# Gates and routing factors applied per expert block, and expert rows added to the output by accumulating scatters

**Trace summary.** One profiled execution on the slowest core, in us unless ns is written; L12 is line 12 of the kernel. 1 busy time (PEld: TensorE's weight loads), 2 busy tenths in 40 slices (PEclk: granted clock), 3 DMA queues, 4 the chain that ended last, 5 costly groups with the idle time before them and its releaser, 6 DMA issues. The chain is left out here.

```text
span 1530.9 us, 32046 instructions
## 1 busy us (share of the span) xinstructions
PE 1325.0 (87%) x12328; PEld 882.7 (58%) x12328; DVE 1000.0 (65%) x1776; ACT 989.5 (65%) x1143; POOL 631.4 (41%) x657
## 2 busy tenths in 40 slices
PE   5668999999999999999513999999999999999940
PEld 2423344444444443334313888888888888888830
DVE  5856566666666664222385787777777877877738
ACT  2566887777787778998013667666666666676632
POOL 3644567777777773111324123223222233232124
PEclk9779999999999999999555999999999999999975
DMA  3100000000000000000246456657667566567436
GB/s 109 64 7 8 8 22 22 25 29 29 28 27 29 25 22 22 22 25 23 64 135 220 161 219 235 245 195 248 229 211 252 209 227 253 192 241 238 132 127 223
DMA packets 108950, 183.80 MB, mean 120 GB/s; under 512 B 7732, under 2 KB 82484, under 8 KB 108856
## 3 DMA queue, kind: packets, MB, share of 16 engines
q1 hardware_dynamic: 101368, 162.05, 30.6%
q0 software_dynamic: 7488, 20.46, 4.2%
HBM read 159.66 MB, written 22.82 MB: 119 GB/s over the span
## 5 line engine op out<-in xcount | busy, mean ns | idle before, releaser
L384 ACT ACTIVATE EX<-psS 128x1024 f32<-128x1024 f32 x512 | 502.3, 1025 | 124.7 <-PE psS L763 121.1
L1437 PE MATMUL psG<-xh,wh 128*128 128x256 f16 x1248 | 342.3, 274 | 3.4 <-issue 2.0
L1437 PE MATMUL psG<-xh,wl 128*128 128x256 f16 x1248 | 342.3, 274 | 0.0
L1437 PE MATMUL psG<-xl,wh 128*128 128x256 f16 x1248 | 342.3, 274 | 0.0
L791 PE MATMUL psO<-EX,V 128*17 128x256 f32 x4096 | 273.5, 385 | 0.0
L1318 DVE SCALAR_TENSOR_TENSOR wl<-wf,wh 128x2048 f16<-128x2048 f32 x117 | 266.8, 2281 | 0.0
L1110 ACT ACTIVATE wh<-wf 128x2048 f16<-128x2048 f32 x117 | 223.6, 1912 | 0.0
L1131 ACT ACTIVATE sg<-psG 128x512 f32<-128x512 f32 x156 | 93.2, 597 | 177.2 <-PE psG L1437 177.2
L763 PE MATMUL psS<-QT,KT 64*128 64x512 f16 x1024 | 195.0, 390 | 12.9 <-ACT EX L384 5.9
L1172 POOL TENSOR_TENSOR gate<-cnt 128x1 f32<-128x1 f32 x39 | 9.5, 244 | 408.8 <-DVE come L1359 399.4
L1421 PE MATMUL psY<-wh,hh 128*128 128x256 f16 x624 | 170.9, 274 | 2.3 <-issue 2.3
(11 more groups left out here) (195 smaller groups left out, 1897.2 us busy)
## 6 DMA issues: line engine op xcount, KB each, us to landing
wf<-w SPq DMA_DIRECT2D x117, 1024.0 KB, 8.3
wf<-ys_dram SPq DMA_DIRECT2D x16, 512.0 KB, 5.9
xA<-x SPq DMA_DIRECT2D x32, 128.0 KB, 2.1
xC<-x SPq DMA_DIRECT2D x32, 128.0 KB, 2.3
x_dram<-x SPq DMA_DIRECT2D x32, 128.0 KB, 1.7
h_dram<-h SPq DMA_DIRECT2D x32, 128.0 KB, 1.7
X<-x_dram SPq DMA_DIRECT2D x1, 4096.0 KB, 15.0
y<-X SPq DMA_DIRECT2D x8, 512.0 KB, 3.1
```

The costliest lines, as they stand in the source:

```text
L384: nc.scalar.activation(EX[:, n % EXN, :], psS[n % 2][:].rearrange("p h q -> p (h q)"), ACT.Exp, scale=SCALE).then_inc(b_exp, 1)
L1437: mm = nc.tensor.matmul(psG[p % 2][:, g, n, :], (wh, wl)[a][:, u, n, k * F + f * P:k * F + (f + 1) * P], (xh, xl)[b][:, u, k, :], start=(k ...
```

**Timings so far.**

| what | value |
|---|---|
| time, median of 3 runs | 1530.9 us (1529.7 to 1531.96) |
| time of the profiled execution | 1532.69 us |
| span of the profiled execution | 1530.9 us |
| PE busy | 1325.0 us, 87% |
| DVE busy | 1000.0 us, 65% |
| ACT busy | 989.5 us, 65% |
| POOL busy | 631.4 us, 41% |
| DMA share of 16 engines, 900 to 1440 us | hardware queue 54.8%, software queue 10.1% |
| PE busy between 1475 and 1531 us | 0.00 us |

**Task.**

```python
mod = (_silu(L0_c) @ L0_wmod).reshape(L0_c.shape[0], 6, 1, -1)
sa, ca, ga, sb, cb, gb = (mod[:, 0], mod[:, 1], mod[:, 2], mod[:, 3], mod[:, 4], mod[:, 5])
ga = (2 * (ga >= 0) - 1) * jnp.maximum(jnp.abs(ga), 0.25)
gb = (2 * (gb >= 0) - 1) * jnp.maximum(jnp.abs(gb), 0.25)
h = _layernorm(x, axis=-1) * (1 + ca) + sa
x = x + ga * attention(h, qkv_w, qkv_b, out_w, out_b)
h = _layernorm(x, axis=-1) * (1 + cb) + sb
logits = h @ gate_w
mult, sel = _sparse_mixer_routing(logits)      # two experts and two factors for each token
w = jnp.sum(mult[:, :, None] * (sel[:, :, None] == jnp.arange(E)[None, None, :]), axis=1)
y = jax.nn.silu(jnp.einsum('th,ehf->etf', h, w1)) * jnp.einsum('th,ehf->etf', h, w3)
out = jnp.einsum('etf,efh,te->th', y, w2, w)
return x + gb * out
```

**Modification.** The attention stage writes x1 straight into the output. `mod_dram` rows of gb are spread to `gb_dram`, one row for each token (four DMAs of 1 MB, DRAM to DRAM), and the factors, divided by the weight scale 64, go to `mult_dram`. In the expert stage GpSimd gathers, for block i-1 in its body i, the factor of each row (4 bytes) and the gate row of each row (1 KB), in four more indirect DMAs. ScalarE applies the factor as it empties PSUM (two activations where there was one), GpSimd multiplies by the gate rows, and the scatter adds into the output (`compute_op=ALU.add`), with a wait for the landing of the scatter before it; padding rows are dropped by the bounds check. The order in GpSimd's body is now factors(i-1), scatter(i-2), gather(i+2). The end stage, `X1`, `gbB` and `ys_dram` are gone. In attention, the five steps that turn modulation rows into gates (VectorE) move from the third start step into the first body, and `gates()` moves from body 2 to body 3; the reloads of x for tiles 5 to 9 are issued ahead of the wait for the modulation rows. The core of the diff:

```diff
-    x1_dram = nc.dram_tensor("x1_dram", (B * S, D), F32, kind="Internal").ap()
     h2_dram = nc.dram_tensor("h2_dram", (B * S, D), F32, kind="Internal").ap()
-
-    ys_dram = nc.dram_tensor("ys_dram", (2 * B * S + BLOCKS * ROWS, D), F32, kind="Internal").ap()
+    gb_dram = nc.dram_tensor("gb_dram", (B * S, D), F32, kind="Internal").ap()
+    mult_dram = nc.dram_tensor("mult_dram", (2 * B * S, 1), F32, kind="Internal").ap()
+
+    out_rows = out.rearrange("b s d -> (b s) d")
...
+            x1_v = out_rows.rearrange("(g p) d -> p g d", p=P)
             h2_v = h2_dram.rearrange("(g p) d -> p g d", p=P)
             for w in ALL:
+                if 1 <= w.b <= B:
+                    sp.dma_start(gb_dram[(w.b - 1) * S:w.b * S, :], m6[0, w.b - 1, GB:GB + 1, :].to_broadcast([S, D])).then_inc(gb_st, 16)
...
+            def mod_gates(k):
+
+                dve.wait_ge(mod_ready, k + 1)
                 m4 = mod.rearrange("b (s d) -> b s d", s=4)
-                nc.vector.tensor_scalar(sgn, m4[:, 0::3, :], 0.0, 2.0, ALU.is_ge, ALU.mult).then_inc(mod_ready, 1)
-                nc.vector.tensor_scalar(m4[:, CB - GA, :], m4[:, CB - GA, :], 1.0, None, ALU.add)
-                dve.wait_ge(mod_ready, 2)
-                nc.vector.tensor_scalar(sgn, sgn, -1.0, None, ALU.add).then_inc(mod_ready, 1)
-                dve.wait_ge(mod_ready, 3)
-                nc.vector.tensor_tensor(m4[:, 0::3, :], m4[:, 0::3, :], sgn, ALU.mult).then_inc(mod_ready, 1)
-                dve.wait_ge(mod_ready, 4)
-                nc.vector.tensor_scalar(m4[:, 0::3, :], m4[:, 0::3, :], 0.25, None, ALU.max).then_inc(mod_ready, 1)
-                dve.wait_ge(mod_ready, 5)
-                nc.vector.tensor_tensor(m4[:, 0::3, :], m4[:, 0::3, :], sgn, ALU.mult).then_inc(mod_ready, 1)
+                if k == 0:
+                    ins = nc.vector.tensor_scalar(sgn, m4[:, 0::3, :], 0.0, 2.0, ALU.is_ge, ALU.mult)
+                elif k == 1:
+                    nc.vector.tensor_scalar(m4[:, CB - GA, :], m4[:, CB - GA, :], 1.0, None, ALU.add)
+                    ins = nc.vector.tensor_scalar(sgn, sgn, -1.0, None, ALU.add)
+                elif k == 3:
+                    ins = nc.vector.tensor_scalar(m4[:, 0::3, :], m4[:, 0::3, :], 0.25, None, ALU.max)
+                else:
+                    ins = nc.vector.tensor_tensor(m4[:, 0::3, :], m4[:, 0::3, :], sgn, ALU.mult)
+                ins.then_inc(mod_ready, 1)
...
+                if w.b == 0:
+                    mod_gates(0)
...
-            sp.dma_start(X1[:], rows(x1_dram)).then_inc(s_x1, 16)
             blocks(sp, body)
-            y_v = ys_dram[0:2 * B * S, :].rearrange("(n g p) d -> p n g d", n=2, p=P)
-            out_v = rows(out.rearrange("b s d -> (b s) d"))
-
-            def load(g):
-                for n in range(2):
-                    sp.dma_start(ya[:, g % YB, n, :, :], y_v[:, n, g * END:(g + 1) * END, :]).then_inc(f_y[g % YB], 16)
-
-
-            sp.wait_ge(s_ys[0], 32 * (BLOCKS // 2 + 1))
-            sp.wait_ge(s_ys[1], 32 * (BLOCKS // 2))
-            for g in range(YB):
-                load(g)
-            for g in range(ENDS):
-                sp.wait_ge(f_x, g + 1)
-                sp.dma_start(out_v[:, g * END:(g + 1) * END, :], X1[:, g * END:(g + 1) * END, :]).then_inc(s_out, 16)
-                if g + YB < ENDS:
-                    load(g + YB)
-            sp.wait_ge(s_out, 16 * ENDS)
...
+                act.wait_ge(s_mr[v], 16 * RC * (b // 2) + 16 * RC)
                 if reused(b, 2):
-                    act.wait_ge(s_ys[v], 32 * (b // 2))
-                nc.scalar.activation(yr[:, v, :, :], psY[v][:], ACT.Copy, scale=1.0 / WS).then_inc(m_y, 1)
+                    act.wait_ge(s_ys[v], 16 * RC * (b // 2))
+                for r in range(RC):
+                    ins = nc.scalar.activation(yr[:, v, r, :], psY[v][:, r, :], ACT.Copy, scale=mrow[:, v, r:r + 1])
+                ins.then_inc(m_y, 1)
...
-            act.wait_ge(r_mult, 1)
-            for g in range(ENDS):
-                act.wait_ge(f_y[g % YB], 32 * (g // YB + 1))
-                for t in range(END):
-                    y = ya[:, g % YB, 0, t, :]
-                    ins = nc.scalar.activation(y, y, ACT.Copy, scale=mult[:, 0, g * END + t:g * END + t + 1])
-                ins.then_inc(f_first, 1)
...
+            def factors(v, b):
+                pool.wait_ge(l_of, b + 1)
+                if reused(b, 2):
+                    pool.wait_ge(m_y, b + 1)
+                pool.wait_ge(gate_mr, b + 1)
+                nc.gpsimd.tensor_tensor(gate[:, 2 + v:3 + v], cnt[:, 0:1], cnt[:, 0:1], ALU.add).then_inc(gate_mr, 1)
+                for r in range(RC):
+                    nc.gpsimd.indirect_dma_start(mrow[:, v, r:r + 1], None, mult_dram,
+                                                 bass.IndirectOffsetOnAxis(ap=of[:, v, 1, r:r + 1], axis=0)).then_inc(s_mr[v], 16)
+                    nc.gpsimd.indirect_dma_start(gr[:, v, r, :], None, gb_dram,
+                                                 bass.IndirectOffsetOnAxis(ap=of[:, v, 0, r:r + 1], axis=0)).then_inc(s_gr[v], 16)
+
+
+
+            def scatter(v, b):
+                pool.wait_ge(l_go, b + 1)
+                pool.wait_ge(m_y, b + 3)
+                pool.wait_ge(s_gr[v], 16 * RC * (b // 2) + 16 * RC)
+                nc.gpsimd.tensor_tensor(yr[:, v, :, :], yr[:, v, :, :], gr[:, v, :, :], ALU.mult).then_inc(m_yg, 1)
+                pool.wait_ge(m_yg, b + 1)
+                if reused(b, 1):
+                    pool.wait_ge(s_ys[1 - v], 16 * RC * ((b + v) // 2))
+                pool.wait_ge(gate_out, b + 1)
+                nc.gpsimd.tensor_tensor(gate[:, 4 + v:5 + v], cnt[:, 0:1], cnt[:, 0:1], ALU.add).then_inc(gate_out, 1)
+                for r in range(RC):
+                    nc.gpsimd.indirect_dma_start(out_rows, bass.IndirectOffsetOnAxis(ap=go[:, v, r:r + 1], axis=0),
+                                                 yr[:, v, r, :], None, bounds_check=B * S - 1, oob_is_err=False,
+                                                 compute_op=ALU.add).then_inc(s_ys[v], 16)
+
+            pool.wait_ge(s_in, 48)
             gather(0, 0)
             gather(1, 1)
-
-            def scatter(v, b):
-
-                pool.wait_ge(l_go, b + 1)
-                pool.wait_ge(m_y, b + 3)
-                pool.wait_ge(gate_out, b + 1)
-                nc.gpsimd.tensor_tensor(gate[:, 2 + v:3 + v], cnt[:, 0:1], cnt[:, 0:1], ALU.add).then_inc(gate_out, 1)
-                for r in range(RC):
-                    nc.gpsimd.indirect_dma_start(ys_dram, bass.IndirectOffsetOnAxis(ap=go[:, v, r:r + 1], axis=0),
-                                                 yr[:, v, r, :], None).then_inc(s_ys[v], 16)
+            pool.wait_ge(r_mult, 1)
+            nc.gpsimd.dma_start(mult_dram.rearrange("(p n) a -> p (n a)", p=P), mult[:].rearrange("p n t -> p (n t)")).then_inc(s_mult, 16)
 
             def body(u, i, more):
+                if reused(i, 1):
+                    if isinstance(i, int) and i == 1:
+                        pool.wait_ge(s_mult, 16)
+                    factors(1 - u, i - 1)
+                if reused(i, 2):
+                    scatter(u, i - 2)
                 if ahead(i, 2):
                     gather(u, i + 2)
-                if reused(i, 2):
-                    scatter(u, i - 2)
             blocks(pool, body)
+            factors((BLOCKS - 1) % 2, BLOCKS - 1)
             for b in (BLOCKS - 2, BLOCKS - 1):
                 scatter(b % 2, b)
-            for g in range(ENDS):
-                x = X1[:, g * END:(g + 1) * END, :]
-                pool.wait_ge(s_x1, 16)
-                pool.wait_ge(f_gate, g + 1)
-                nc.gpsimd.tensor_tensor(x, x, ya[:, g % YB, 0, :, :], ALU.add).then_inc(f_x, 1)
+            for v in range(2):
+                pool.wait_ge(s_ys[v], 16 * RC * ((BLOCKS + 1 - v) // 2))
...
+                    if p == 0 and reused(i, 1):
+                        of_list(1 - u, i - 1)
...
-            dve.wait_ge(r_mult, 1)
-            for g in range(ENDS):
-                acc = ya[:, g % YB, 0, :, :]
-                dve.wait_ge(f_first, g + 1)
-                for t in range(END):
-                    ins = nc.vector.scalar_tensor_tensor(out=acc[:, t, :], in0=ya[:, g % YB, 1, t, :],
-                                                         scalar=mult[:, 1, g * END + t:g * END + t + 1], in1=acc[:, t, :],
-                                                         op0=ALU.mult, op1=ALU.add)
-                ins.then_inc(f_both, 1)
-                dve.wait_ge(f_both, g + 1)
-                gb = gbB[:, g * END // TPB, :].rearrange("p (a d) -> p a d", a=1).to_broadcast([P, END, D])
```

More of the change, by code:

```diff
@@ L49 @@
 ROUND = 1.5 * 2.0 ** 23
-END = 4
-ENDS = NT // END
-YB = 4
 WS = 64.0
@@ L58, in adaln, with attention @@
     mod_dram = nc.dram_tensor("mod_dram", (B, 6 * D), F32, kind="Internal").ap()
-    x1_dram = nc.dram_tensor("x1_dram", (B * S, D), F32, kind="Internal").ap()
```

(109 more changed lines are left out.)

1 line of the change is left out of this document (removed).

**After the run.** The changed kernel took 1590.7 us, the median of 4 runs (1589.5 to 1592.0); the kernel before, on the same chip, took 1530.3 us. The ratio is 1.04, 95% interval 1.0384 to 1.0415: slower by 60 us. The profiled execution after has a span of 1587.5 us.

A forecast was written before the change was run, and what follows sets the result against it. The prediction took TensorE in the expert blocks, and an end stage in which TensorE does nothing, to bound the kernel. Sum: 1530.9 - 45 (end) - 2 (start) + 1 (steady state) = about 1485 us, 80% between 1474 and 1508.

The forecast's parts named there:

- The end: Stage after the last down product: 63.0 us would shrink to about 18 us, saving 45 us.
- The start: Start stage before attention: moving VectorE's gate steps into the first body, hidden behind the exponentials, would save 2 us.
- The steady state: Expert blocks of 16.16 us: 7 us of added GpSimd work fits 10.9 us idle; 1 us lost in all.
- a small slack: Expert blocks: the row gather lands 22 us after the block's start, where TensorE wants it at 24.
- the way to the other side: Expert blocks: slower scatters or extra gathers make the row gather late, giving 1533 us or more; chance of slower 0.07.
- the late gather: Expert blocks: row gather landing after 24 us in every block; each 1.3 us late costs about 48 us over 37 blocks.
- The durations: GpSimd in the blocks: each indirect DMA occupies it about 1.0 us plus 0.3 us of issue, four about 5.2 us.
- The scatter: GpSimd in the blocks: priced like any indirect DMA at about 1.0 us; accumulating scatters taking longer was named a danger.
- The DMA traffic: Expert blocks: extra DMA load of the accumulating writes, counted together with slips at 1 us.
- the gate multiplication: GpSimd in each block: 128x512 takes half of the 2.4 us of a 128x1024 addition, counted as 1.2 us.

**Why the prediction was wrong.**

**The main cause.** The change put the gather of the next rows last in GpSimd's body, behind four more indirect DMAs, a multiplication and slower scatters, and each indirect DMA that starts while VectorE runs an instruction with two SBUF inputs is held until that instruction ends (gathers took 2.46 to 2.79 us in the median under the weight remainders, and 0.95 to 0.99 beside an idle VectorE). TensorE then waited 67.3 us for gathered rows, and for the same matmuls it was busy 30.7 us longer, at a granted clock of 0.95 instead of 0.99 in the blocks: nearly all of the 98.9 us that the 39 blocks grew. With nothing changed but VectorE's 2.28 us weight remainders (what float16 leaves of the weights) cut to one column, the same kernel took 1495.1 us instead of 1590.7; with those remainders in four pieces, the same work, it took 1528.8; with only the gather put back to the front of the body, 1539.7.

**The end.** I said that 63 us behind the last product would shrink to 18 and save 45. The 18 was nearly right (19.3 measured from the product's start), the 63 was not. I took the row "1467.07 0.86 PE psY" of the chain of waits for the last product, but the chain leaves TensorE there for other engines, and TensorE's last down product started at 1473.6 us. The stage was 57.3 us long and 38.0 were saved. The chain says what the end waited for, not when an engine stopped.

**The start.** I counted 2 us for the gate steps of the modulation moved into the first attention body. Alone, that part of the change took 4 us off (1527.4 against 1531.4 us). The size was small by half. That part also moved the reading of the gates one body later and issued reloads of x earlier, so it is not shown that the gate steps made the gain.

**The steady state, the step that failed.** I counted 7 us of added work for GpSimd in each block, against 10.9 us of idle time, put the landing of the row gather 22 us behind the block's start with TensorE wanting it at 24, and allowed 1 us for all blocks together. It cost 98.9, or 2.5 in each: 1.7 of waiting for rows, and most of the rest the lower clock, which the sum had at nothing. That there is only a small slack was right (with the remainders cut short TensorE still waited 4.9 us for rows, in five waits), and so was the way to the other side: I named the late gather and priced it at 1.3 us per block, for 1533 us, with a chance of 0.07. Both inputs to it were too low, because I took GpSimd's durations to be the same whatever VectorE does beside it:

- The durations. I priced each DMA with the 1.0 us of the kernel before. There, all but one of the 134 between 900 and 1440 us had started when VectorE was idle, in an instruction with a PSUM input, or at the start of a 0.68 us one. Spread over the whole block they meet the 2.28 us remainders. In the same window the changed kernel's scatters, gate-row, row and factor gathers took 123.9 + 92.4 + 80.3 + 68.4 = 365.0 us. At the means of the kernel whose remainders were cut to one column (56 x 1.600 + 58 x 0.953 + 57 x 1.007 + 58 x 0.959) they would have taken 257.9, so the holds were 107.1 us over 29 blocks, 3.7 us in each. The one-column addition ahead of the row gather was held too: 1.68 us on average, against 0.79 with the remainders cut short and 0.19 in the kernel before.
- The scatter. One that adds into the output occupies GpSimd for 1.57 to 1.62 us where a plain one takes 1.01 to 1.03; two of them are 1.2 us in each block. Alone this is not the cause: with plain scatters the kernel still took 1592.4 us, since half of them then started under a remainder and waited out what they had saved.

The Trainium skill states the rule behind the holds, in "SBUF — State Buffer", section "SBUF: two separate sides": VectorE and GpSimd share one pair of SBUF ports, held for a whole instruction by whichever starts first, and a VectorE instruction with two SBUF inputs takes it against a GpSimd one that reads SBUF. The runs here agree in both directions: indirect DMAs took up to 3.5 us under the weight remainders and their usual time under VectorE's instructions that read PSUM, and, with the row gather in front, a VectorE instruction of 0.68 us with two SBUF inputs took 1.76 beside the multiplication. I worked from durations alone and never laid the two engines' timelines side by side.

**The DMA traffic**, which I had listed as a danger, was none: the row gather took 6.0 us from issue to landing, against 6.7 before, and with the remainders cut short the blocks took 641.5 us, against 640.2 before the change, at a DMA share of 0.73 instead of 0.61.

**What the gate multiplication costs** I had put at 1.2 us of GpSimd's idle time. That is its duration, but its price can be far higher: with the gather in front, cutting the multiplication to one column of each row tile changed 1539.7 into 1491.1 us. Part of that is VectorE's, which was held once in most blocks while TensorE waited for its weight remainders (22.4 us from 870 to 1340 us). Part goes with GpSimd, which came to be so late with the factors that ScalarE waited 23.8 us for them from 1340 us on, a wait that is gone without the multiplication. How the 49 us divide is not shown. The time that I forecast, 1485 us, is there in outline (1491.1 us in this kernel and 1495.1 in the one with the remainders cut short, both of which leave out part of the work), but not with this order, these instruction lengths and this multiplication together. Whether a complete kernel can reach it, for instance with the multiplication on another engine, was not tried.

**What to carry to other kernels.**

Before filling GpSimd's idle time with work, look at what VectorE runs in that time: an indirect DMA that takes 1.0 us in one place takes 2.7 us in another, and a 1.3 us multiplication made VectorE's weight remainders 1.5 us longer where the two met. Whether that costs time depends on who waits: in the kernel with the remainders cut short the multiplication still held VectorE in each block, and the blocks took their old time. In a queue that works in program order, issue first what TensorE waits for: that one move was worth 51 us here. Its blocks got 53.8 us shorter, 28.1 of them by TensorE's busy time, since the granted clock came back to 1.00. And where GpSimd works beside VectorE, split VectorE's long instructions with two SBUF inputs: four pieces cost 0.2 us more unheld (2.5 against 2.28) and gave 62 us back.

**What the runs showed of the hardware.**

- A held indirect DMA ends a fixed time behind the end of VectorE's weight remainder, 0.8 to 0.9 us for a gather and 1.4 to 1.5 us for an adding scatter. That is nearly the whole of their unheld time, so they do their work when the other instruction is over. Even the four-byte factor gathers are held, up to 2.80 us.
- An indirect gather of 128 rows occupies GpSimd for 0.95 to 1.01 us whether a row has 4 bytes or 1 KB.
- `compute_op=ALU.add` on an indirect scatter of 128 rows costs GpSimd about 0.6 us more than a plain one (1.57 to 1.62 against 1.01 to 1.03 us), with the same bounds check.
- VectorE's tiny copies of lists (128x2) rose from 0.16 us to up to 0.40 in the changed kernel, and the modulation's gate steps on 4x512, which had taken up to 1.6 us in the start stage, took 0.4 to 0.7 us in the first body. In the start stage GpSimd ran two-input additions and multiplications until 31.7 us, and the two gate steps after that took 0.4 and 0.7 us there too. GpSimd's instructions may be the cause of both; no run here isolates it.
